# Attention scores and the shared down product in plain fp32, with the expert weights' splitting and the routing moved

### What does this kernel compute?

```python
h = layernorm(x) * (1 + ca) + sa
q, k, v = h @ Wq, h @ Wk, h @ Wv            # 16, 4, 4 heads of 128; q and k rotated (rope)
scores = einsum('bhqd,bhkd->bhqk', q, k) * HEAD_DIM ** -0.5 + causal
out = einsum('bhqk,bhkd->bhqd', softmax(scores), v)
x = x + ga * (out.reshape(B, S, -1) @ Wo)
h = layernorm(x) * (1 + cb) + sb
shared = (silu(h @ sg.T) * (h @ su.T)) @ shared_down.T * sigmoid(h @ sgate.T)
topk_w, topk_ids = top_k(softmax(h @ gate_w.T), 4)
for e in range(16):
    coef = sum(where(topk_ids == e, topk_w, 0))
    acc += ((silu(h @ w1[e].T) * (h @ w3[e].T)) @ w2[e].T) * coef[:, None]
x = x + gb * (shared + acc)
```

### What does the change do?

- Scores: q and k are no longer split. GpSimd's last addition of the rotation writes qT and kT as plain fp32, and each product is one fp32 matmul in place of three fp32r passes.
- Shared down product: the product of silu and up stays plain fp32, the down weights are loaded into place unsplit, and each of a step's products is one fp32 matmul in place of three; act_hi and act_rest are gone.
- Layout: room is made below the attention buffers for three experts. 3 expert pieces are split in sequence 1 of attention, 9 in the shared stage (all remainders by DVE, none by GpSimd), 8 in the expert tiles.
- Routing of a sequence is cut in four lumps on DVE (best_experts, routing and nth_of_token, picks, slots); picks and slots come a sequence later, and so do the scatters. x_of_tile has 4 buffers in place of 3.

The diff, cut to its core:

```diff
         with ExitStack() as scope:
+            at(scope, "first_experts", [P, 3 * W_EXPERT], F32)
             wo = at(scope, "wo", [P, HEADS, HID], F32)
             v = at(scope, "v", [P, 2, NT, KV * HD], F32R)
-            qT = at(scope, "qT", [P, 2, 2, 2, SEQ], F32R)
-            kT = at(scope, "kT", [P, 2, 2, SEQ], F32R)
+            qT = at(scope, "qT", [P, 2, 2, SEQ], F32)
+            kT = at(scope, "kT", [P, 2, SEQ], F32)
             pT = at(scope, "pT", [P, 2, 2 * SEQ + 2 * P], F32R)
             oT = at(scope, "oT", [P, 2, SEQ], F32)
-            spare = at(scope, "spare", [P, 1024 + 4096 + 512], F32)
             kwork = at(scope, "kwork", [P, 512], F32)
             cosT = at(scope, "cosT", [P, SEQ], F32)
...
+        BELOW_SHARED = 3 * W_EXPERT + 13824 + 4096
         with ExitStack() as scope:
-            at(scope, "below_shared", [P, EXPERTS // 2 * W_EXPERT], F32)
-            at(scope, "below_act", [P, 3584 - 4 * HALF], F32)
+            at(scope, "below_shared", [P, BELOW_SHARED], F32)
             on_act = at(scope, "on_act", [P, 2, 2, HALF], F32)
             sgu = at(scope, "sgu", [P, SHARED_CHUNKS, 2, KC, 2, P], F32R)
-            sdn = at(scope, "sdn", [P, SHARED_CHUNKS, 2, HID], F32R)
-            sact = at(scope, "sact", [P, 2, 2, HALF], F32R)
...
-        SHARED_AT = SPLITS
+        EXPERT_PIECES = (("gu", 0, 2), ("gu", 2, 2), ("dn", 0),
+                         ("dn", 2), ("gu", 4, 2), ("gu", 6, 2), ("dn", 4), ("gu", 8, 2), ("dn", 6), ("gu", 10, 2), ("gu", 12, 1), ("dn", 8),
+                         ("gu", 13, 2), ("dn", 10), ("gu", 15, 2), ("dn", 12), ("gu", 17, 2), ("gu", 19, 2), ("dn", 14), ("gu", 21, 1))
+        IN_ATTENTION, IN_SHARED = 3, 9
+        FIRST_AT = SPLITS
+        SHARED_AT = FIRST_AT + IN_ATTENTION
         SHARED_ORDER = [EXPERT_CHUNKS + n for n in (0, 1, 2, 3, 5, 4)]
         EXPERTS_AT = SHARED_AT + SHARED_CHUNKS
-
-        HALF_OF_EXPERTS = (("dn", 0), ("gu", 0, 2), ("gu", 2, 2), ("dn", 2), ("gu", 4, 2),
-                           ("dn", 4), ("gu", 6, 2), ("gu", 8, 2), ("dn", 6), ("gu", 10, 1))
-        expert_pieces = [(kind, first + half * (EXPERTS // 2 if kind == "dn" else EXPERT_CHUNKS // 2), *n)
-                         for half in range(2) for kind, first, *n in HALF_OF_EXPERTS]
-        PIECES = EXPERTS_AT + len(expert_pieces)
-        SECOND_HALF_AT = EXPERTS_AT + len(HALF_OF_EXPERTS)
-        LAST_OF_FIRST_AT = EXPERTS_AT + 7
+        LAST_AT = EXPERTS_AT + IN_SHARED
+        PIECES = LAST_AT + len(EXPERT_PIECES) - IN_ATTENTION - IN_SHARED
+
+        IN_TILE = (0, 1, 2, 4, 5, 6, 8, 9)
+        LOAD_AFTER = (2, 2, 2, 2) + tuple(t + 5 for t in IN_TILE[:-RAW])
+
+        def expert_piece(i):
+            return EXPERT_PIECES[i - FIRST_AT if i < SHARED_AT else i - EXPERTS_AT + IN_ATTENTION]
+
+        def pieces_in_tile(t):
+            return [LAST_AT + j for j, at in enumerate(IN_TILE) if at == t]
...
+            for i in range(FIRST_AT, SHARED_AT):
+                load_expert_piece(i)
+            for i in range(SHARED_AT, EXPERTS_AT):
+                wait_split(sp, i - RAW)
+                sp.dma_start(raw[:, i % RAW, 0:512], up_d[SHARED_ORDER[i - SHARED_AT]]).then_inc(raw_in[i % RAW], 16)
+                if i == SHARED_AT + RAW - 1:
+                    sp.wait_ge(q_ok, UNITS * BATCH)
+                    for n in range(SHARED_CHUNKS):
+                        sp.dma_start(sdn[:, n, :], down_d[SHARED_ORDER[n]]).then_inc(sdn_in, 16)
+            for i in range(EXPERTS_AT, LAST_AT):
...
             def scores(b, p):
                 u, g, r = UNITS * b + p, p // 2, p % 2
-                pe.wait_ge(q_lo, u + 1)
+                pe.wait_ge(q_add, u + 1)
                 if p % 2 == 0:
-                    pe.wait_ge(k_lo, KV * b + g + 1)
+                    pe.wait_ge(k_add, KV * b + g + 1)
                 if not (b == 0 and p == 0):
                     pe.wait_ge(exp_ok, u)
                 nc.tensor.matmul(s0_ps[:, :, :], ident_bf[:, :], causal[:, :, :], start=True, stop=False, skip_group_check=True)
                 for j in range(2):
-                    for qs, ks in PASSES:
-                        nc.tensor.matmul(s0_ps[:, j, :], qT[:, r, qs, j, 0:P], kT[:, g % 2, ks, 0:P],
-                                         start=False, stop=(qs + ks == 0), skip_group_check=True)
+                    nc.tensor.matmul(s0_ps[:, j, :], qT[:, r, j, 0:P], kT[:, g % 2, 0:P], start=False, stop=True, skip_group_check=True)
                 for j in range(2):
-                    for n, (qs, ks) in enumerate(PASSES):
-                        nc.tensor.matmul(s1_ps[:, j, :], qT[:, r, qs, j, P:SEQ], kT[:, g % 2, ks, :],
-                                         start=(j == 0 and n == 0), stop=False, skip_group_check=True)
+                    nc.tensor.matmul(s1_ps[:, j, :], qT[:, r, j, P:SEQ], kT[:, g % 2, :], start=(j == 0), stop=False, skip_group_check=True)
...
             def down(s):
-                pe.wait_ge(a_lo, s + 1)
+                pe.wait_ge(prod_ok, s + 1)
+                if s == 0:
+                    pe.wait_ge(sdn_in, 16 * SHARED_CHUNKS)
                 n, half, rows = s % SHARED_CHUNKS, s // SHARED_CHUNKS, rows_of(s)
                 for t in range(4):
-                    for k, (as_, ws) in enumerate(PASSES):
-                        mm = nc.tensor.matmul(y2_ps[2 * half + t // 2][:, t % 2, :], sact[rows, s % 2, as_, t * P:(t + 1) * P],
-                                              sdn[rows, n, ws, :], start=(n == 0 and t % 2 == 0 and k == 0), stop=(n == SHARED_CHUNKS - 1 and k == 2), skip_group_check=True)
+                    mm = nc.tensor.matmul(y2_ps[2 * half + t // 2][:, t % 2, :], prod[s % 2][rows, t * P:(t + 1) * P],
+                                          sdn[rows, n, :], start=(n == 0 and t % 2 == 0), stop=(n == SHARED_CHUNKS - 1), skip_group_check=True)
                 mm.then_inc(down_ok, 1)
...
                         split_hi(SHARED_AT + 2 * p - 8)
                         split_hi(SHARED_AT + 2 * p - 7)
+                    if b == 1 and p in (1, 3, 5):
+                        split_hi(FIRST_AT + (p - 1) // 2)
                     o_split(b, p)
...
                 act.wait_ge(g_ok, s + 1)
                 r, rows = s % 2, rows_of(s)
                 if s == 0:
-                    act.wait_ge(q_lo, UNITS * BATCH)
+                    act.wait_ge(q_add, UNITS * BATCH)
                 if s >= 2:
-                    act.wait_ge(a_lo, s - 1)
+                    act.wait_ge(prod_ok, s - 1)
                 if s in HALF_STEPS:
+                    act.wait_ge(down_ok, s - 1)
                     nc.scalar.activation(prod[r][rows], g_ps[REST:2 * REST, :], ACT.Copy)
                 nc.scalar.activation(silu[r][rows], g_ps[rows, :], ACT.Silu).then_inc(silu_ok, 1)
-
-            def act_hi(s):
-                act.wait_ge(prod_ok, s + 1)
-                if s >= 2:
-                    act.wait_ge(down_ok, s - 1)
-                r, rows = s % 2, rows_of(s)
-                nc.scalar.activation(sact[rows, r, 0, :], prod[r][rows], ACT.Copy).then_inc(a_hi, 1)
 
             def x_split(t):
...
-            act_hi(0)
             o_split(b, p)
             silu_of(1)
-            act_hi(1)
             split_hi(SHARED_AT + 4)
             silu_of(2)
-            act_hi(2)
             h_split(norm2(b), b)
             split_hi(SHARED_AT + 5)
             silu_of(3)
             row_evict(b, bank[3])
-            act_hi(3)
             nc.scalar.preload_act_table(ACT.Exp)
             router_exps(b)
             nc.scalar.preload_act_table(ACT.Silu)
-            silu_of(4)
-            act_hi(4)
-            for s, after in zip(range(5, STEPS), ((0,), (1,), (2, 3), (4,), (5, 6), (7,), (8, 9))):
+            for s in range(4, STEPS):
                 silu_of(s)
-                act_hi(s)
-                for i in after:
-                    split_hi(EXPERTS_AT + i)
+                split_hi(EXPERTS_AT + s - 4)
+            split_hi(EXPERTS_AT + 8)
             x_split(0)
             x_split(1)
             expert_silu(0)
...
                 act_of_split(i)
                 if i > 0:
                     expert_out(i - 1)
-                if SECOND_HALF_AT + i < PIECES:
-                    split_hi(SECOND_HALF_AT + i)
+                for piece in pieces_in_tile(i):
...
-            def q_split(b, p):
-                u, r = UNITS * b + p, p % 2
-                dve.wait_ge(q_add, u + 1)
-                if not (b == 0 and p < 2):
-                    dve.wait_ge(s_ok, u - 1)
-                nc.vector.tensor_copy(qT[:, r, 0], rot[:, r]).then_inc(q_hi, 1)
-                dve.wait_ge(q_hi, u + 1)
-                nc.vector.tensor_tensor(qT[:, r, 1], rot[:, r], qT[:, r, 0].bitcast(F32), ALU.subtract).then_inc(q_lo, 1)
-
-            def k_split(b, g):
-                n, r = KV * b + g, g % 2
-                dve.wait_ge(k_add, n + 1)
-                if not (b == 0 and g < 2):
-                    dve.wait_ge(s_ok, 2 * n - 2)
```

(152 more changed lines are left out.)

59 lines of the change are left out of this document (26 added, 33 removed).

### What did one profiled run look like?

The page is one execution under the profiler, slowest core; times in us unless marked ns, Lnnn a source line. Parts: engine busy times, 40 slices in busy tenths (PEclk is TensorE's granted clock), DMA queues, the critical chain, the costliest instruction groups (busy, mean ns, idle before and its releaser), DMA issues.

```text
span 490.7 us, 9563 instructions
## 1 busy us (share of the span) xinstructions
PE 423.9 (86%) x2795; PEld 384.1 (78%) x2795; DVE 354.7 (72%) x949; ACT 277.9 (57%) x777; POOL 307.9 (63%) x260
## 2 busy tenths in 40 slices
PE   3688899999999998999999898985788999999700
PEld 3687698889998997988988687774687899999700
DVE  4967877768879878878787965676778766566326
ACT  3426757757575665657667644633568665656400
POOL 2565586667665598865899546475045677777723
PEclk9979999999999999999999999997689999999955
DMA  8910089999930001000000223234679778878574
GB/s 256 372 50 0 2 277 345 339 339 340 327 117 2 1 24 47 25 1 1 25 37 35 65 73 88 80 98 154 161 197 249 115 124 137 134 129 132 66 223 140
DMA packets 55450, 65.34 MB, mean 133 GB/s; under 512 B 3560, under 2 KB 48744, under 8 KB 55400
## 3 DMA queue, kind: packets, MB, share of 16 engines
q1 hardware_dynamic: 47096, 54.04, 36.3%
q0 software_dynamic: 8304, 10.69, 13.4%
HBM read 29.09 MB, written 35.62 MB: 132 GB/s over the span
## 4 chain that ended last, share of the span: by engine, by line
PE 51%; DVE 18%; issue 10%; POOL 10%; ACT 6%; DMA 4%; SPq 1%; DVEq 0%; POOLq 0%; ACTq 0%
PE bank L636 9%; PE bank L660 6%; PE bank L540 6%; PE bank L458 5%; POOL x_rows L1691 3%; PE bank L509 3%; PE bank L496 3%; PE bank L603 3%; PE bank L492 2%; PE bank L523 2%; PE bank L648 2%; PE bank L468 2%; POOL work L1670 2%; PE bank L477 2%; PE bank L622 2%
## 5 line engine op out<-in xcount | busy, mean ns | idle before, releaser
L1705 POOL DMA_INDIRECT sums<-out_of,ids x47 | 73.1, 1556 | 36.2 <-ACT out_of L1067 23.7
L1670 POOL TENSOR_TENSOR work<-work,rsum 128x768 f32<-128x768 f32 x32 | 47.1, 1473 | 64.7 <-DVE rsum L1220 64.6
L636 PE MATMUL bank<-w_all,xT 128*128 x282 | 59.0, 346 | 5.9 <-DVE xT L1414 5.0
L540 PE MATMUL bank<-wo,oT 128*128 128x256 f32 x256 | 60.8, 380 | 0.0
L458 PE MATMUL bank<-hT,wq 128*128 128x256 f32 x384 | 55.5, 296 | 0.4 <-DVE work L1179 0.4
L636 PEld LDWEIGHTS bank<-w_all,xT 128*128 128x128 f32 x282 | 46.2, 196 | 8.2 <-issue 8.2
L458 PEld LDWEIGHTS bank<-hT,wq 128*128 128x128 f32 x384 | 50.5, 199 | 1.5 <-issue 1.0
L540 PEld LDWEIGHTS bank<-wo,oT 128*128 128x128 f32 x256 | 46.6, 190 | 5.5
L660 PE MATMUL bank<-w_all,aT 88*128 x282 | 45.1, 295 | 0.0
L603 PE MATMUL bank<-hT,sgu 128*128 128x512 f32 x132 | 37.7, 433 | 8.4 <-ACT on_act L1034 8.4
L1655 POOL TENSOR_TENSOR work<-work 128x512 f32<-128x512 f32 x32 | 42.4, 1324 | 3.7 <-DVE work L1179 1.3
(11 more groups left out here) (202 smaller groups left out, 1067.1 us busy)
## 6 DMA issues: line engine op xcount, KB each, us to landing
x_rows<-blank SPq DMA_DIRECT2D x4, 4968.0 KB, 37.0
x_of_tile<-x_rows SPq DMA_DIRECT2D x47, 138.0 KB, 2.8
raw<-gate_up_dram SPq DMA_DIRECT2D x10, 512.0 KB
sums<-blank SPq DMA_DIRECT2D x3, 1152.0 KB, 8.0
summed<-sums SPq DMA_DIRECT2D x12, 256.0 KB, 5.0
raw<-down_dram SPq DMA_DIRECT2D x8, 352.0 KB
raw<-wq_dram SPq DMA_DIRECT2D x4, 512.0 KB
wo<-wo_dram SPq DMA_DIRECT2D x4, 512.0 KB, 9.7
```

The source lines that it names most:

```text
L540: mm = nc.tensor.matmul(y_ps[:, t, :], oT[:, j, t * P:(t + 1) * P], wo[:, 2 * p + j, :], start=(p == 0 and j == 0 and t == 0), stop=(p == ...
L636: mm = nc.tensor.matmul(gu_ps[t % 2], xT[:, t % 2, xsel, kc, :], w_gu[:, e, ws, kc, :, :].rearrange("p e g n -> p (e g) n"), start=(k == 0 ...
L1670: nc.gpsimd.tensor_tensor(e, e, by, ALU.mult).then_inc(norm_ok, 1)
L1705: nc.gpsimd.indirect_dma_start(sums_d[t % SUMS][:, :], bass.IndirectOffsetOnAxis(ids[:, t % IDS:t % IDS + 1], 0), out_of[:, t % 4, :], Non ...
```

### What were the times without the change?

| what | value |
|---|---|
| time of three runs | 490.57, 492.5, 498.99 us; median 492.5 us |
| profiled execution, own time / span | 492.5 us / 490.7 us |
| busy: PE / DVE / POOL / ACT | 423.9 / 354.7 / 307.9 / 277.9 us |
| PE busy from 25 to 275 us (attention) | 239 of 250 us |
| PE in attention, waiting for DVE's q split (L489 waits for L1195) | 6.3 us in 7 waits, the longest 2.4 us |
| first product of an expert tile starts | 354.24 us |
| one expert tile later on, from the chain (starts 391.84, 393.96, 396.06 us) | 2.1 us |
| last expert product ends | 463.5 us |

### What was predicted before the run?

TensorE was taken to bound attention (busy 239 of 250 us), but not the kernel from 325 to 375 us. The sum was 492.5 - 10 + 3.6 - 14 - 1 = 471 us, lowered to 470, range 456 to 484.

### What happened to the run time?

Change in run time: +1.6%.

The changed kernel takes 499.8 us (median of 4 runs, 498.63 to 502.94) against 493.46 us before (4 runs): a ratio of 1.0158, 95% interval 1.0083 to 1.0234. It is slower by 1.6%. The forecast was 470 us, 456 to 484.

A forecast was written before the change was run, and what follows sets the result against it.

The forecast's parts named there:

- the three expert pieces split there fit in the slack: Attention: splitting three expert pieces there was claimed to fit in the engines' slack; no size was given.
- the one given: Shared stage: VectorE's nine pieces and late scatters cancel its gain; 495 us or past 502; chances 0.09 within 2%, 0.03 slower.
- TensorE gains about 0.16 us a unit: Attention scores: plain fp32 costs 1.3 us against 1.46 us a unit, saving TensorE 5 us in 32 units.
- the 10 us forecast for attention: Attention: minus 10 us, from cheaper scores (5 us) and most of TensorE's 6.3 us of waits for q and k splits.
- I expect most of these waits to go: Attention: most of TensorE's 6.3 us of waits for the q and k splits go, with qT ready a unit earlier.
- 1.73 against 1.43 us a step: Shared down product: plain fp32 costs TensorE more per step, plus 3.6 us in 12 steps.
- 14 us less and 3.6 us more: Shared stage: 14 us saved by the new order of splits, 3.6 us added by the dearer down product.
- 14 of 20 us: From 325 to 375 us: some 20 us lost to the order of splits, of which 14 us were counted as gained.
- The scatters, feared as the next limit: Shared stage: scatters must still end before the first rows are gathered, so only 14 of 20 us were counted.
- 1 us less was forecast: From 375 to 400 us: 1 us of the 1.5 us idle there was to go.
- The two large terms: Attention, minus 10 us, and the shared stage, minus 14 us with 3.6 us added for the down product.

### Why was the prediction wrong?

The main cause of the slower time is a stall in attention. ScalarE, in its fixed order, comes to the split of the first expert piece at 109.5 us, while the piece's load is issued by SyncE only behind 20 MB of zeroing and lands at 135.1 us; TensorE stands for 23.3 us and starts again at half its clock. With only those loads issued ahead of the zeroing the kernel took 475.64 us in place of 499.8 us, 3.5% less than the kernel before. With the splits moved two units (about 14 us) later and the loads left, the stall shrank to 10.2 us and the time to 485.18 us.

Point by point:

- **The step that failed: "the three expert pieces split there fit in the slack."** It got no term in the sum and no reason. What it left out is when the data come, and in front of what the wait stands. A rival for it was missing too: the one given put the danger in the shared stage. Measured at the start of the first shared gate product, the step cost 30 us: 21.9 us for the loads' place in the queue (296.7 us, with the loads ahead of the zeroing 274.8 us) and 8.3 us for the splits themselves. With no split in attention the product started at 263.8 us, 11.0 us earlier, of which 8.3 us lie in the sequence with the splits; the rest comes before it, and no run ties it to the splits.
- **The splits don't fit even with their data there.** VectorE's remainders take up to five times as long beside GpSimd's rotation (1352 against 268 ns for 128 columns), and VectorE isn't slack in a unit, as the next maxima wait behind them. TensorE then waits 2.3 us, and the granted clock falls to its lower level for 6.8 us. The Trainium skill, "SBUF — State Buffer", section "SBUF: two separate sides", says that a VectorE instruction with two SBUF inputs and a GpSimd instruction that reads SBUF lock each other out for a whole instruction. The trace agrees: the remainders read two SBUF tensors, the rotation reads SBUF, and the two slow remainders ended 0.41 and 0.15 us after the GpSimd instruction beside it. No run took GpSimd's work away, so the lock as the mechanism wasn't shown.
- **The scores: the price right, the gain near by luck in part.** "TensorE gains about 0.16 us a unit": 1.31 us against 1.46 us. Of the 10 us forecast for attention, 8.4 us were measured with the scores alone changed. But 5.1 us of these came before the first output projection (42.4 against 47.5 us), where the wait of 2.4 us for the q split went and with it 6.8 us at the lower clock, which the sum didn't count (an estimate from the 6.8 us at half clock: 3.4 us). In the 16 units of sequences 1 and 2 nothing was gained (126.8 against 126.4 us), as new waits of TensorE, 2.7 us for VectorE's routing the largest, took the place of those for the q split. "I expect most of these waits to go" was right, that time follows was not. Without any expert split in attention and with the routing in lumps these units took 123.3 us, and attention gained 11.8 us (263.8 against 275.6 us). What the lumps gave alone, no run shows.
- **The down product: right.** "1.73 against 1.43 us a step" is what the trace shows. As the splits of the activations on ScalarE and VectorE went with it, the down product alone in plain fp32 still made the kernel faster, 486.38 against 491.95 us.
- **The shared stage: right in kind, too small.** 14 us less and 3.6 us more, -10.4 us net, were forecast; it was -15.2 us. TensorE is busy for 62.6 of the 63 us from 297 to 360 us at a granted clock of 1.0: nearly all of the idle time went, not 14 of 20 us. The scatters, feared as the next limit, weren't on the chain of that stage. With the down product alone changed the stage took 3.8 us less; the rest is put down, by subtraction alone, to the new order of pieces, routing and scatters.
- **The expert tiles:** 1 us less was forecast, 0.8 us more came. This carries nothing.
- **The sum.** With no expert piece split in attention the kernel took 469.09 us, with 470 us forecast for the change as it stood. That is so near by luck in part: attention gained 11.8 us where 10 were forecast, the shared stage 14.0 us where 10.4 were, and the expert tiles took 2.0 us more where 1 less was forecast. The two large terms were of the right size, and one was missing.

The strongest rival to the queue was that the zeroing's traffic itself slows attention. It doesn't: at the same 339 GB/s TensorE was busy for 50.0 of 50 us from 75 to 125 us.

### What carries over to other kernels?

When work is moved into an earlier stage, look up when its data can arrive: find its load in the issuing engine's order and add up the bytes ahead of it, as an engine with fixed order stops everything behind a wait. A large transfer that nobody needs soon (here 20 MB of zeroing, issued from 62 us on and first written over at 229 us) belongs behind every small load that is needed soon. And an engine's idle share isn't slack for a long instruction: ask what stands behind it, and how long it takes beside what the other engines do then (here 1352 ns in place of 268 ns). Last, a stage that gains as much as was forecast may have gained it elsewhere: compare unit by unit, and look at the granted clock of each.

### What did the runs show of the hardware?

- Three of the four zeroing writes of 4,968 KB held the issuing engine for about 15 us each (15.18, 15.19, 14.82 us), so that a load of 512 KB behind them was issued some 49 us later than the first of them, and then took 24.1 us to land.
- The lower granted clock came 1.3 us after a single wait of 2.3 us (scores of 1.06 and 1.91 us in place of 0.61 and 1.03 us) and within one of 2.4 us in the kernel before, not only in the long stall of 23.3 us. A wait of 2.1 us in the kernel with the scores alone changed left it at full.
- VectorE subtractions of two SBUF tensors of 384 and 128 columns took 1673 and 1352 ns beside GpSimd's tensor work and 540 and 268 ns away from it. One of 512 columns took as long beside a GpSimd instruction on 2 columns as with GpSimd idle (685 and 677 ns).
